# Expert weights split into fp16 halves during the first attention instead of during routing

**Trace summary.** One profiled execution on the slowest core, in us unless ns is written; L12 is line 12 of the kernel. 1 busy time (PEld: TensorE's weight loads), 2 busy tenths in 40 slices (PEclk: granted clock), 3 DMA queues, 4 the chain that ended last, 5 costly groups with the idle time before them and its releaser, 6 DMA issues. The chain is left out here.

```text
span 3290.1 us, 78798 instructions
## 1 busy us (share of the span) xinstructions
PE 2774.9 (84%) x25545; PEld 1824.1 (55%) x25546; DVE 1931.1 (59%) x5006; ACT 1595.4 (48%) x4199; POOL 1084.7 (33%) x1909
## 2 busy tenths in 40 slices
PE   6999999999999610899999759999999999999555
PEld 3666666666666410566666426666666666666322
DVE  4666666666666466222222346666666666666597
ACT  4555555555555332333333345555555555555233
POOL 3434343343433200222222234443443343343202
PEclk9999999999999855899999769999999999999775
DMA  2000000000000163000000430000000000000201
GB/s 77 16 22 14 16 18 15 20 14 21 14 15 15 47 206 97 25 28 29 27 29 29 137 108 22 16 14 21 14 14 15 20 14 15 20 14 9 72 0 40
DMA packets 80237, 111.73 MB, mean 34 GB/s; under 512 B 9066, under 2 KB 66362, under 8 KB 79626
## 3 DMA queue, kind: packets, MB, share of 16 engines
q1 hardware_dynamic: 74666, 95.48, 9.3%
q0 software_dynamic: 5472, 14.95, 1.4%
HBM read 86.54 MB, written 23.86 MB: 34 GB/s over the span
## 5 line engine op out<-in xcount | busy, mean ns | idle before, releaser
L330 POOL TENSOR_SCALAR att_probs<-att_probs,att_rinv 100x361 f32<-100x361 f32 x1024 | 592.1, 591 | 1191.1 <-DVE att_rinv L536 1187.9
L542 DVE COPY att_pt<-att_ptps 128x300 f32<-128x300 f32 x1024 | 433.5, 464 | 276.7 <-PE att_ptps L706 273.3
L436 ACT ACTIVATE att_probs<-att_masked,att_negmax 100x361 f32<-100x361 f32 x512 | 301.4, 590 | 378.0 <-DVE att_negmax L528 333.6
L436 ACT ACTIVATE att_probs<-att_score,att_negmax 100x361 f32<-100x361 f32 x512 | 283.5, 559 | 295.1 <-DVE att_negmax L531 293.7
L417 ACT ACTIVATE att_k_hi<-att_ring 128x361 f16<-128x361 f32 x512 | 241.7, 472 | 300.5 <-PE att_ring L658 291.4
L724 PE MATMUL att_av<-att_pt,att_v 128*64 128x100 f32 (+1 forms) x6144 | 378.5, 258 | 3.0 <-DVE att_pt L542 2.8
L528 DVE CUSTOM_DVE_ANT_0 att_masked<-att_score,att_maskb 100x361 f32<-100x361 f32 x512 | 252.1, 530 | 204.7 <-PE att_score L697 198.8
L724 PEld LDWEIGHTS att_av<-att_pt,att_v 128*64 128x64 f32 (+1 forms) x6144 | 278.1, 136 | 142.3 <-issue 136.6
L706 PE MATMUL att_ptps<-att_ident,att_probs 100*128 100x100 f32 x3072 | 352.8, 250 | 3.8 <-POOL att_probs L330 3.3
L706 PEld LDWEIGHTS att_ptps<-att_ident,att_probs 100*128 100x128 f32 x3072 | 309.5, 140 | 75.8 <-POOL att_probs L330 6.9
L531 DVE TENSOR_REDUCE att_negmax<-att_score 100x2 f32<-100x722 f32 x256 | 232.2, 907 | 167.2 <-PE att_score L697 165.8
(11 more groups left out here) (280 smaller groups left out, 6546.5 us busy)
## 6 DMA issues: line engine op xcount, KB each, us to landing
route_w_stage<-in_moe_w SPq DMA_DIRECT2D x64, 316.0 KB, 3.3
att_c_main<-in_ctx_main SPq DMA_DIRECT2D x64, 180.5 KB, 2.6
att_c_rem<-in_ctx_rem SPq DMA_DIRECT2D x64, 180.5 KB, 2.6
rows<-att_out SPq DMA_DIRECT2D x64, 100.0 KB
sum_y<-moe_y SPq DMA_DIRECT2D x10, 640.0 KB, 9.6
att_x<-in_x SPq DMA_DIRECT2D x32, 100.0 KB
route_x<-rows SPq DMA_DIRECT2D x5, 640.0 KB, 5.4
moe_xn<-route_xn SPq DMA_DIRECT2D x5, 640.0 KB, 3.8
```

The source lines that it names most:

```text
L330: nc.gpsimd.tensor_scalar(probs[:, h % 4, 0:KEYS], probs[:, h % 4, 0:KEYS], rinv[:, h:h + 1], 1.0, ALU.mult, ALU.mult).then_inc(norm_done, 1)
L436: nc.scalar.activation(probs[:, h % 4, 0:KEYS], src, ACT.Exp, scale=sign, bias=negmax[:, h:h + 1], accum_out=rowsum[:, h:h + 1]).then_inc( ...
L542: nc.vector.tensor_copy(pt_sb[:, h % PT_RING, :], pt_ps[h % 2][:, 0:KEY_TILES * SEQ]).then_inc(pt_done, 1)
```

**Starting point.**

| | before |
|---|---|
| time, median of 3 runs | 3293.26 us (3292.49 to 3294.58) |
| the profiled execution's own time | 3291.94 us |
| its span | 3290.1 us |
| PE busy | 2774.9 us (84%) |
| DVE busy | 1931.1 us (59%) |
| ACT busy | 1595.4 us (48%) |
| POOL busy | 1084.7 us (33%) |
| DMA moved | 111.73 MB, 34 GB/s on average |
| mean granted TensorE clock | 0.928 |

**Task.**

```python
x = x + _L0_xattn_ref(_layernorm(x), ctx_768, Wq, Wk, Wv, Wo, bo)   # 32 x 100 tokens, 361 keys, 16 heads of 64
x = x + _L0_ffn_ref(_layernorm(x), ...)                             # 8 experts of width 816, 2 per token
x = x + _L1_xattn_ref(_layernorm(x), ctx_768, ...)
x = x + _L1_ffn_ref(_layernorm(x), ...)

# _L0_ffn_ref
scores = softmax(xf @ gate_w.T + gate_b)
top_w, top_idx = top_k(scores, 2)
top_w = top_w / (top_w.sum(-1, keepdims=True) + 1e-20)
comb = zeros((N, E)).at[arange(N)[:, None], top_idx].add(top_w)
for each expert: h = silu((xf @ gw.T + gb) * (xf @ uw.T + ub)); acc += w[:, None] * (h @ dw.T + db)
```

**Modification.** During the first attention, each of the 32 bodies takes 1264 of the 40448 weight columns. SyncE loads them into one of two buffers. ScalarE writes the high half in four chunks of 316 columns after steps 7, 9, 11 and 13. GpSimd scales the chunk in place and subtracts the high half, after steps 8, 10, 12 and 14. SyncE stores both halves to device memory. Routing loses its pieces; ScalarE issues 16 loads there, one per expert and half (128 x 5056 fp16, 1.29 MB each), before anything else, and waits for them at its end.

```diff
+SPARE_CHUNK = 316
+SPARE_CHUNKS = 4
+SPARE_COLS = SPARE_CHUNK * SPARE_CHUNKS
+SPARE_HI_STEPS, SPARE_LO_STEPS = (7, 9, 11, 13), (8, 10, 12, 14)
...
+                def load_spare(n, par):
+                    sp.dma_start(sw_in[:, par, :], spare_in[:, bass.ds(n * SPARE_COLS, SPARE_COLS)]).then_inc(sw_landed[par], 16)
+
+                def store_spare(n, par):
+
+                    sp.wait_ge(sw_los, SPARE_CHUNKS * (n + 1))
+                    carry(sp)
+                    cols = bass.ds(n * SPARE_COLS, SPARE_COLS)
+                    sp.dma_start(spare_hi_out[:, cols], sw_hi[:, par, :]).then_inc(sw_stored[par], 16)
+                    sp.dma_start(spare_lo_out[:, cols], sw_lo[:, par, :]).then_inc(sw_stored[par], 16)
...
                     if kind != "first":
                         store(b - 1, 1 - par, half - 1 if par == 0 else half)
+                        if spare is not None:
+                            store_spare(b - 1, 1 - par)
+                            load_spare(b + 1, 1 - par)
...
+                def spare_lo(b, par, k):
+
+                    cols = slice(SPARE_CHUNK * k, SPARE_CHUNK * (k + 1))
+                    alone(pool, sw_his, SPARE_CHUNKS * b + k + 1)
+                    nc.gpsimd.tensor_scalar(sw_in[:, par, cols], sw_in[:, par, cols], W_SCALE, 1.0, ALU.mult, ALU.mult).then_inc(sw_scaled, 1)
+                    alone(pool, sw_scaled, SPARE_CHUNKS * b + k + 1)
+                    nc.gpsimd.tensor_tensor(sw_lo[:, par, cols], sw_in[:, par, cols], sw_hi[:, par, cols], ALU.subtract).then_inc(sw_los, 1)
...
                         if s >= 1:
                             normalise(b, s - 1)
+                        if spare is not None and s in SPARE_LO_STEPS:
+                            spare_lo(b, par, SPARE_LO_STEPS.index(s))
...
+                def spare_hi(b, par, half, k):
+
+                    if k == 0:
+                        alone(act, sw_landed[par], 16 * half + 16)
+                        if not (isinstance(b, int) and b < 2):
+                            alone(act, sw_stored[par], 32 * half)
+                    cols = slice(SPARE_CHUNK * k, SPARE_CHUNK * (k + 1))
+                    nc.scalar.activation(sw_hi[:, par, cols], sw_in[:, par, cols], ACT.Copy, scale=W_SCALE).then_inc(sw_his, 1)
...
                                 job(b + 1, 1 - par, slot, kind, b)
+                        if spare is not None and s in SPARE_HI_STEPS:
+                            spare_hi(b, par, half, SPARE_HI_STEPS.index(s))
...
 # routing
-                    for j in range(PIECES_PER_GROUP):
-                        n = g * PIECES_PER_GROUP + j + STAGES
-                        load_piece(n, n % STAGES, n // STAGES)
-                later_pieces(sp, GROUPED + STAGES, load_piece)
...
+                for e in range(EXPERTS):
+                    cols = slice(EXPERT_COLS * e, EXPERT_COLS * (e + 1))
+                    act.dma_start(w_hi[:, cols], weights_hi[:, cols]).then_inc(w_in, 16)
+                    act.dma_start(w_lo[:, cols], weights_lo[:, cols]).then_inc(w_in, 16)
                 act.wait_ge(const_in, 16 * CONSTS)
...
-                    grouped_pieces(piece_hi, g)
...
-                later_pieces(act, GROUPED, piece_hi)
+                act.wait_ge(w_in, 16 * 2 * EXPERTS)
...
-                    grouped_pieces(piece_lo, g)
                     dve.wait_ge(logit_full, g + 1)
...
-                later_pieces(dve, GROUPED, piece_lo)
```

More of the change, by code:

```diff
@@ L63, in attention_phase @@
 def attention_phase(nc, name, x_in, x_out, ctx_main, ctx_rem, wq, wk_main, wk_rem, wv_main, wv_rem, wo,
-                    bo_row, identity, mask=None, gamma=None, beta=None):
+                    bo_row, identity, mask=None, gamma=None, beta=None, spare=None):
     second_ln = gamma is not None
@@ L96, in attention_phase @@
             masked = sb("masked", [SEQ, 2, KEYS], F32)
+        if spare is not None:
+            spare_in, spare_hi_out, spare_lo_out = spare
+            sw_in = sb("sw_in", [P, 2, SPARE_COLS], F32)
+            sw_hi, sw_lo = sb("sw_hi", [P, 2, SPARE_COLS], F16), sb("sw_lo", [P, 2, SPARE_COLS], F16)
+            sw_landed = [sem(f"sw_landed{i}") for i in range(2)]
+            sw_stored = [sem(f"sw_stored{i}") for i in range(2)]
+            sw_his, sw_los, sw_scaled = sem("sw_his"), sem("sw_los"), sem("sw_scaled")
         x_sb = sb("x", [SEQ, 2, DIM], F32)
@@ L280, in load_later @@
                     load_c(b, par, half, True)
+                if spare is not None:
+                    for n in range(2):
+                        load_spare(n, n)
                 body(0, 0, 0, "first")
@@ L287, in _ @@
                 store(BATCH - 3, 1, 0)
+                if spare is not None:
+                    store_spare(BATCH - 3, 1)
+                    load_spare(BATCH - 1, 1)
+                    store_spare(BATCH - 2, 0)
                 store(BATCH - 2, 0, 0, "last")
+                if spare is not None:
+                    store_spare(BATCH - 1, 1)
+                    for par in range(2):
+                        sp.wait_ge(sw_stored[par], 32 * (BATCH // 2))
                 store(BATCH - 1, 1, 0, "tail")
@@ L797 @@
 EXPERT_COLS = 4 * FF + F_TILES * DIM
[L798 to L801, removed]
 HALF_FF = FF // 2
@@ L818, in moe_alone, with moe_phase @@
         eng.sem_inc(carried, 1)
-def moe_phase(nc, x_in, x_out, weights, biases, bias_pick, down_bias, router, router_bias, descending, numbers,
+def moe_phase(nc, x_in, x_out, weights_hi, weights_lo, biases, bias_pick, down_bias, router, router_bias, descending, numbers,
               tile_numbers, before, identity, finished):
@@ L842, in moe_phase @@
             picks_at = sb("picks_at", [P, BLOCKS + 1], I32)
-            moe_route(nc, x_in, xn_rows, weights, router, router_bias, descending, numbers, tile_numbers, before,
+            moe_route(nc, x_in, xn_rows, weights_hi, weights_lo, router, router_bias, descending, numbers, tile_numbers, before,
                       identity, w_hi, w_lo, comb, top_w, source, target, weights_at, picks_at, finished)
@@ L847, in moe_phase, with moe_route @@
         moe_sum(nc, x_in, y_rows, x_out, down_bias, identity, comb, top_w)
-def moe_route(nc, x_in, xn_rows, weights, router, router_bias, descending, numbers, tile_numbers, before, identity,
+def moe_route(nc, x_in, xn_rows, weights_hi, weights_lo, router, router_bias, descending, numbers, tile_numbers, before, identity,
               w_hi, w_lo, comb, top_w, source, target, weights_at, picks_at, finished):
@@ L868, in moe_route @@
         xt_lo = sb("xt_lo", [P, 2, CHUNK], F16)
-        w_stage = sb("w_stage", [P, STAGES, PIECE], F32)
         ident = sb("ident", [P, P], F32)
@@ L907, in moe_route @@
         x_landed = [sem(f"x_landed{i}") for i in range(2)]
-        w_landed = [sem(f"w_landed{i}") for i in range(STAGES)]
-        w_his, w_los = sem("w_his"), sem("w_los")
+        w_in = sem("w_in")
         consts_ready, carried = sem("consts_ready"), sem("carried")
@@ L932, in xt_pieces @@
             return [(2 * t + k, t, k * T_BANK, (T_BANK, CHUNK - T_BANK)[k]) for t in range(2) for k in range(2)]
[L934 to L942, removed]
-            for j in range(PIECES_PER_GROUP):
-                body(g * PIECES_PER_GROUP + j, j % STAGES, g * (PIECES_PER_GROUP // STAGES) + j // STAGES)
         with nc.Block() as block:
@@ L964, in _ @@
                     sp.dma_start(dst, src).then_inc(const_in, 16)
[L966 to L972, removed]
                 for g in range(GROUPS):
@@ L999, in _ @@
             def _(act):
-                def piece_hi(n, buf, half):
-                    alone(act, w_landed[buf], 16 * half + 16)
-                    nc.scalar.activation(w_hi[:, bass.ds(n * PIECE, PIECE)], w_stage[:, buf, :], ACT.Copy, scale=W_SCALE).then_inc(w_his, 1)
+                for e in range(EXPERTS):
+                    cols = slice(EXPERT_COLS * e, EXPERT_COLS * (e + 1))
+                    act.dma_start(w_hi[:, cols], weights_hi[:, cols]).then_inc(w_in, 16)
+                    act.dma_start(w_lo[:, cols], weights_lo[:, cols]).then_inc(w_in, 16)
                 act.wait_ge(const_in, 16 * CONSTS)
@@ L1993, in build, with run_attention @@
     rows = [nc.dram_tensor(f"rows{i}", (TOKENS, DIM), F32, kind="Internal").ap() for i in range(3)]
-    finished = run_attention(nc, 0, d, d["x"], rows[0])
-    moe_phase(nc, rows[0], rows[1], *[d[n] for n in MOE_NAMES], d["identity"], finished)
+    halves = [nc.dram_tensor(f"moe_w_{n}", (P, EXPERTS * EXPERT_COLS), F16, kind="Internal").ap() for n in ("his", "los")]
+    finished = run_attention(nc, 0, d, d["x"], rows[0], (d["moe_w"], *halves))
+    moe_phase(nc, rows[0], rows[1], *halves, *[d[n] for n in MOE_NAMES[1:]], d["identity"], finished)
     run_attention(nc, 1, d, rows[1], rows[2])
     mlp_phase(nc, rows[2], out, *[d[n] for n in MLP_NAMES], d["identity"])
-def run_attention(nc, layer, d, x_in, x_out):
+def run_attention(nc, layer, d, x_in, x_out, spare=None):
```

(3 more changed lines are left out.)

**After the run.** Change in run time: -0.66%.

| | before | after |
|---|---|---|
| time, median | 3293.81 us (3292.49 to 3294.58, 4 runs) | 3271.69 us (3270.56 to 3273.34, 4 runs) |
| ratio to before | | 0.9934, 95% interval 0.9916 to 0.9951 |
| span of the profiled execution | 3290.1 us | 3270.3 us |
| DMA moved | 111.73 MB | 153.16 MB |

The kernel became 22 us faster; 46 us were forecast. Set side by side with the earlier trace rows, VectorE's timeline of the changed kernel shows where the stages end. Columns are start us, us, engine, line, operation, and in brackets the idle time before it and what ended that.

What follows compares the result with a forecast made beforehand. TensorE was taken to bound the first attention, and VectorE and ScalarE, taking turns on 64 weight pieces, to limit routing. Savings of 56 us less charges of 6 and 4 gave 46 us, so 3247 us, between 3226 and 3279.

Steps and rivals of the forecast that it cites:

- the last 24 pieces: Routing, after the tables: weight pieces from 1274.15 to 1305.07 us, 31 us, vanish if the halves have landed by then.
- five groups give back 25 us: Routing: without weight pieces between last token split and logits, 8.6 us per group, five groups save about 25 us.
- The bare wait for the logit matmuls: Routing, each group: with the weight pieces gone, this wait remains, put at some 3.5 us.
- charged 4 us to attention: First attention: four ScalarE splits and eight GpSimd operations per batch fit in idle time; 4 us for the whole stage.
- The rival by which each batch loses 1.6 us on TensorE's path: First attention: slack misses the chunks, 51 us lost over 32 batches, time 3298 us; chance of slower 0.06.
- the load of 20.7 MB is hidden behind the shortened stage: Routing: with 6.6 MB of tokens, 86 to 127 us against a 116 us stage; probably hidden, or some us late.
- I charge 6 us: Routing: cost of queueing all halves at once, ahead of constants and tokens, put at 6 us.

**Why the prediction was right in direction and wrong in size.**

The main cause of the outcome: routing lost 69 us of weight pieces but began 47 us later, because the 16 loads of the halves, issued first, shared the DMA engines with the small constants and tokens that routing must have before it can start. With those loads issued behind the five groups instead, the gap between attention and routing was 12 us in place of 60, and the kernel took 3235.1 us in place of 3271.7.

- The forecast was that the last 24 pieces, 31 us behind the routing tables, go entirely. Right: the stretch from the tables to the experts fell by 31.1 us.
- The forecast was that five groups give back 25 us. The mechanism was right and the size too small: they gave 37.9 us. The bare wait for the logit matmuls had been put at 3.5 us per group; it was 1.06 to 1.17 us.
- The forecast charged 4 us to attention for eight GpSimd and four ScalarE operations per batch. With the split put into attention and routing left as it was, the kernel took 3293.6 us against 3293.4, so the charge is nil within about 3 us. The rival by which each batch loses 1.6 us on TensorE's path did not occur.
- The forecast was that the load of 20.7 MB is hidden behind the shortened stage. So it was at its end: the experts start 0.9 us after the tables. The load also ran faster than the 215 to 316 GB/s it had been reckoned with: 398 GB/s over the stretch. Its first part, though, was not hidden behind anything, as the next point shows.
- The step that failed is "I charge 6 us" for halves queued ahead of constants and tokens. It measured 46.8 us. No row stood behind the 6 us: the forecast reckoned total bytes against the DMA rate and left out who waits for whom. ScalarE's first load and SyncE's first transfer were issued at the same time (1134.08 and 1134.09 us), and from there the 16 engines took a row of each queue in turn. Up to and with the last constant SyncE's queue holds 2304 rows, two token loads of 640 and eight constants of 128, which is 144 on each engine; beside 2048 rows of the halves, at 0.4 us a turn, that makes an estimate of 58 us, and the last constant landed 57 us after the first issue. What a constant weighs did not matter: one of 4 KB and one of 64.5 KB each took 3.2 us, and a token load of 640 rows 15.4. With ScalarE issuing the constants and SyncE the halves, the gap stayed at 60.3 us; with the same bytes of halves then cut into packets of 2528 B, it fell to 27.2 us and the time from 3273.6 to 3245.2 us.

The page "DMA: Bandwidth & Descriptors" of the Trainium skill says, under "Queues, rings and completion order", that each DMA engine goes round the queues that have work, a packet at a time. The trace agrees: behind 117 of the 128 rows of one constant a row of the halves starts within 0.03 us and takes 0.38 us. The page puts several descriptors, typically 9 to 17, into a packet; here the queues change after single rows, 0.4 us for one of each, so the measurement differs from that figure.

With the terms as measured, the sum is 37.9 + 31.1 - 46.8 - 1.6 = 20.6 us at the experts' start, and the medians differ by 22.1 us. The 1.6 us at the end of attention go with TensorE's clock: the last sum waited 5.43 us for the last projection in place of 2.96, a wait that began 0.9 us earlier than before. These are two windows of the last projection, first of the kernel before, then of the changed one (busy us of PE, PEld, DVE, ACT, POOL; granted clock, DMA share, GB/s):

```profile
1126.00:1128.00 2.00, 1.19 (x11) 1.10 (x12) 0.57 (x1) 0.06 (x1) 0.00 (x0) 1.00 0.00 0
```

```profile
1126.00:1128.00 2.00, 2.00 (x11) 1.34 (x11) 0.00 (x0) 0.00 (x0) 0.00 (x0) 0.50 0.00 0
```

At a granted clock of 0.50 (1.2 GHz) a matmul of 256 columns took 0.42 us, at 1.00 (2.4 GHz) 0.27 us. Why the clock fell before attention was over is not shown: it also fell with the two issuing engines swapped, but stayed at 1.00 with the same attention and the halves loaded late, or with routing left as it was. TensorE was busy 2.34 of the 4 us from 1120 to 1124 in the changed kernel, where the clock then fell, and as much in the one with routing left as it was, where it did not.

With the halves loaded behind the groups, the whole gain was 58 us, more than the 46 forecast: the change was worth more than was reckoned, and the place of the 16 loads took most of it back.

**What to carry to other kernels.**

When a bulk load is moved to the start of a stage, look for the small transfers that the stage waits for first, and count rows on both queues, not bytes: a small load that took turns with rows of 10112 B waited 0.4 us per row on each engine. Issue the bulk behind the transfers that are waited for early: here it was through near 1190 us and needed only at 1284, and issued behind the groups it gave 37 us more, though it then ended 12 us late. A place between, right behind the last constant, was not run; the kernel with small packets, whose load also ran into the groups, lost 6 us there. Idle time of a side engine between fixed waits took real work for nothing here: chunks of about 1.2 us in gaps of some 2.3 us on GpSimd.

**What the runs showed of the hardware.**

- Halves in rows of 10112 B moved at 419 GB/s (from 1160 to 1190 us, the constants' bytes included). With rows of 2528 B the engines moved 381 to 405 GB/s from 1152 to 1192 us, and the constants landed in 35 to 45% of the time. The halves themselves then took 69.5 us from their first packet to their last, in place of 55.3 us with long rows and the same issuing engines, as more of the tokens' rows took turns with them.
- An issue held its engine when much was outstanding: SyncE's issue of one constant took 11.34 us beside the halves and 0.52 us in the kernel before. The first ten loads of halves held ScalarE for 0.4 to 0.9 us each, each further one for 2.7 to 3.6 us.
